# Counts loaded into TensorE's registers among the feature products, the score minimum ahead of the first node group, and the first pair's weights in halves

### What is the reference?

```python
def reference(x, src, dst, ...):                     # x is 1250 x 768, 20000 edges
    xn = _layernorm(x)
    # graph part: three attention layers of 4 heads with 192 columns
    x1 = relu(xn @ W_ah + b_ah)
    for W, a_s, a_d, b in layers:                    # self loops are added to the edges
        h = (x1 @ W).reshape(N, 4, 192)
        as_n, ad_n = (h * a_s).sum(-1), (h * a_d).sum(-1)
        e = leaky_relu(as_n[src] + ad_n[dst], 0.2)
        alpha = softmax of e over the edges with one dst
        xs.append(relu(segment_sum(alpha * h[src], dst) + b))
    gnn = relu(concat(xs) @ W_out + b_out)
    # mixing part: linear attention of 12 heads over the nodes, then a projection
    x = x + gnn + mix(xn)
    return x + ffn(_layernorm(x))                    # adapter with the best of 4 experts
```

### What was edited?

TensorE's twenty register loads of the counts are taken from the place ahead of the node groups and put one by one behind every second block of three matmuls, from feature product 10 on. On VectorE the conversion of the node numbers moves behind the second tile and the edge work behind the seventh; the DMAs of the edges, of `a_bc` and of the first half layers change places accordingly. ScalarE runs one square root on a constant before the first variance. The minimum of the scores (`low`) is taken ahead of the first node group in place of behind it; the copy of `ab` goes to ScalarE, and `acol`, `ncol` and the subtraction of the minimum to GpSimd. In the last group ScalarE takes the counts ahead of the turned tiles of the group before, and the waits on `turn_free` are set by bank. In the convolutions the first pair's weights are rounded and split in two halves, behind the first tile of `x1T`, and the first product waits for each half by itself.

```diff
--- before.py
+++ after.py
@@ -211,6 +211,7 @@
         stats = sb("stats", [P, 2, 2, 6])
         moments = sb("moments", [P, NT, 2])
         rstd, std, eps = sb("rstd", [P, NT]), sb("std", [P, NT]), sb("eps", [P, 1])
+        root = sb("root", [P, 1])
 
         x_in = [sem(f"x_in{i}") for i in range(6)]
         raw_in = [sem(f"raw_in{i}") for i in range(3)]
@@ -228,6 +229,7 @@
         ROWS = 2
         X1 = tuple((c, o) for c in range(len(CH)) for o in range(KT))
         XL = (8, 14, 2 * NT)
+        REACHED = 10
         TURNED = 13
         TURNS = ((6, 0, 4), (7, 4, 4), (6, 8, 2))
 
@@ -253,9 +255,6 @@
 
             x_rows(0)
             x_rows(1)
-            sp.dma_start(chunk_i[:, :], g["dst_c"]).then_inc(edges_in, 16)
-            sp.dma_start(src_i[:, :], g["src_t"]).then_inc(edges_in, 16)
-            sp.dma_start(dst_i[:, :], g["dst_t"]).then_inc(edges_in, 16)
             x_rows(2)
             x_rows(3)
             hidden_weights(0)
@@ -268,18 +267,21 @@
             x_rows(7)
             x_rows(8)
             x_rows(9)
+            sp.dma_start(chunk_i[:, :], g["dst_c"]).then_inc(edges_in, 16)
+            sp.dma_start(src_i[:, :], g["src_t"]).then_inc(edges_in, 16)
+            sp.dma_start(dst_i[:, :], g["dst_t"]).then_inc(edges_in, 16)
             for o in range(3, KT):
                 sp.wait_ge(raw_in[o % 3], 16)
                 hidden_weights(o)
+            for layer in range(ROWS):
+                sp.dma_start(a_bc[layer][:, :, :], g["a_gat"][layer].partition_broadcast(128)).then_inc(a_in, 16)
+            half_layer(0)
+            half_layer(1)
             sp.wait_ge(ends_ready, 1)
             sp.dma_start(g["dram_ends"].rearrange("e (c u) -> c e u", u=2), ends[:, :, :]).then_inc(ends_in, 16)
             sp.wait_ge(ends_in, 16)
             for k, row in enumerate((lowest_in, highest_in)):
                 sp.dma_start(row[:, :], g["dram_ends"][k].partition_broadcast(NT)).then_inc(ends_in, 16)
-            for layer in range(ROWS):
-                sp.dma_start(a_bc[layer][:, :, :], g["a_gat"][layer].partition_broadcast(128)).then_inc(a_in, 16)
-            half_layer(0)
-            half_layer(1)
             sp.wait_ge(reach_ready, 1)
             sp.dma_start(g["reach_row"][0:1, :], reach[:, :]).then_inc(reach_in, 16)
             sp.wait_ge(xt_full, 2 * NT)
@@ -311,13 +313,16 @@
                 pool.wait_ge(high_ready, o + 1)
                 nc.gpsimd.tensor_tensor(w_low[o][:, :, :], w_raw[o][:, :, :], w_high[o][:, :, :].bitcast(F32),
                                         ALU.subtract).then_inc(low_ready, 1)
+            pool.wait_ge(ab_taken, 1)
+            own.done(nc.gpsimd.tensor_copy(acol[:, :, :], ab[:, :, 0:HEADS].rearrange("p t h -> p h t")))
+            own.done(nc.gpsimd.tensor_scalar(ncol[:, :, :], acol[:, :, :], SLOPE - 1.0, None, ALU.mult))
+            pool.wait_ge(a_low, 1)
+            nc.gpsimd.tensor_scalar(abT[0:HEADS, :], abT[0:HEADS, :], low[:, :], None, ALU.subtract).then_inc(a_low, 1)
 
         @block.vector
         def _(dve):
             own = Counter(dve, dve_own)
             nc.vector.memset(eps[:, :], EPS).then_inc(eps_ready, 1)
-            dve.wait_ge(const_ready, 5)
-            own.done(nc.vector.tensor_copy(node_id[:, :], node_i[:, :]))
 
             def statistics(t):
                 dve.wait_ge(x_in[t % 6], 32 * (t // 6 + 1))
@@ -345,8 +350,10 @@
                 own.done(nc.vector.reciprocal(rstd[:, t:t + 1], std[:, t:t + 1]))
                 nc.vector.tensor_scalar(xN[:, t, :], xN[:, t, :], moments[:, t, 0:1], rstd[:, t:t + 1],
                                         ALU.subtract, ALU.mult).then_inc(xn_ready, 1)
-                if t == 2:
-
+                if t == 1:
+                    dve.wait_ge(const_ready, 5)
+                    own.done(nc.vector.tensor_copy(node_id[:, :], node_i[:, :]))
+                if t == 6:
                     dve.wait_ge(edges_in, 48)
                     own.done(nc.vector.tensor_copy(chunk_f[:, :], chunk_i[:, :]))
                     own.done(nc.vector.tensor_copy(src_f[:, 0:ET], src_i[:, :]))
@@ -396,18 +403,6 @@
                             else:
                                 own.done(last)
 
-            def lowest():
-                aT = abT[0:HEADS, :]
-                dve.wait_ge(at_ready, len(CH))
-                own.done(nc.vector.tensor_reduce(low[:, :], aT, axis=AX.X, op=ALU.min))
-                dve.wait_ge(ab_full, 1)
-                nc.vector.tensor_copy(ab[:, :, :], bank(7)[0:P, 0:NT * 2 * HEADS].rearrange("p (t h) -> p t h", t=NT))\
-                    .then_inc(ab_taken, 1)
-                dve.wait_ge(ab_taken, 1)
-                own.done(nc.vector.tensor_copy(acol[:, :, :], ab[:, :, 0:HEADS].rearrange("p t h -> p h t")))
-                own.done(nc.vector.tensor_scalar(ncol[:, :, :], acol[:, :, :], SLOPE - 1.0, None, ALU.mult))
-                nc.vector.tensor_scalar(aT, aT, low[:, :], None, ALU.subtract).then_inc(a_low, 2)
-
             def has_edge(w):
                 dve.wait_ge(ct_ready, 3 * (w + 1))
                 nc.vector.tensor_scalar(mask[:, w, :], ct[w % 2][:, :], 1.0, None, ALU.min).then_inc(mask_ready, 1)
@@ -419,6 +414,8 @@
             dve.reg_mov(units, 0)
             reached = [(dve.value_load(g["reach_row"][0:1, 2 * w:2 * w + 1], min_val=0, max_val=ET - 1),
                         dve.value_load(g["reach_row"][0:1, 2 * w + 1:2 * w + 2], min_val=1, max_val=ET)) for w in range(NT)]
+            dve.wait_ge(at_ready, len(CH))
+            nc.vector.tensor_reduce(low[:, :], abT[0:HEADS, :], axis=AX.X, op=ALU.min).then_inc(a_low, 1)
             for w in range(NT):
                 with dve.Fori(*reached[w], CE) as unit:
                     for e in range(CE):
@@ -429,9 +426,7 @@
                             .then_inc(hot_ready, 1)
                         nc.vector.tensor_scalar(hot_src[:, e, :], node_id[:, :], src_f[:, bass.ds(unit + e, 1)],
                                                 None, ALU.is_equal).then_inc(hot_ready, 1)
-                if w == 0:
-                    lowest()
-                else:
+                if w:
                     has_edge(w - 1)
             dve.wait_ge(wq_ready, 1)
             nc.vector.tensor_tensor(g["wq_low"][:, :, :], g["wq_raw"][:, :, :], g["wq_high"][:, :, :].bitcast(F32),
@@ -456,6 +451,7 @@
                                      bias=g["bah"][:, o:o + 1]).then_inc(x1_free, 1)
 
             act.wait_ge(eps_ready, 1)
+            nc.scalar.activation(root[:, :], eps[:, :], ACT.Sqrt)
             deviation(0)
             for t in range(NT):
                 if t + 1 < NT:
@@ -486,6 +482,9 @@
             for i, (c0, n) in enumerate(CH):
                 act.wait_ge(at_full, i + 1)
                 nc.scalar.activation(abT[:, c0:c0 + n], bank(4 + i)[0:2 * HEADS, 0:n], ACT.Copy).then_inc(at_ready, 1)
+            act.wait_ge(ab_full, 1)
+            nc.scalar.activation(ab[:, :, :], bank(7)[0:P, 0:NT * 2 * HEADS].rearrange("p (t h) -> p t h", t=NT), ACT.Copy)\
+                .then_inc(ab_taken, 1)
             act.wait_ge(wq_in, 16)
             nc.scalar.activation(g["wq_high"][:, :, :], g["wq_raw"][:, :, :], ACT.Copy).then_inc(wq_ready, 1)
 
@@ -497,13 +496,14 @@
                                          ACT.Copy).then_inc(turn_free, 1)
 
             for w in range(NT):
-                if w:
+                if 0 < w < NT - 1:
                     take_turned(w - 1)
                 if w >= 2:
                     act.wait_ge(mask_ready, w - 1)
                 act.wait_ge(ct_full, w + 1)
                 for c, (c0, n) in enumerate(CH):
                     nc.scalar.activation(ct[w % 2][:, c0:c0 + n], at_window(w, c)[0:P, 0:n], ACT.Copy).then_inc(ct_ready, 1)
+            take_turned(NT - 2)
             take_turned(NT - 1)
 
         @block.tensor
@@ -531,7 +531,18 @@
                 for k in range(KT):
                     last = split_matmul(nc, bank(4 + i % 3)[:, 0:n], (w_high[o][:, k, :], w_low[o][:, k, :]),
                                         (xnh[:, k, c0:c0 + n], xnl[:, k, c0:c0 + n]), k == 0, k == KT - 1)
+                    if i >= REACHED and k % 2 == 0:
+                        load_reach()
                 last.then_inc(x1_full, 1)
+
+            reached = []
+
+            def load_reach():
+                j = len(reached)
+                if j == 0:
+                    pe.wait_ge(reach_in, 16)
+                if j < 2 * NT:
+                    reached.append(pe.value_load(g["reach_row"][0:1, j:j + 1], min_val=j % 2, max_val=ET - 1 + j % 2))
 
             pe.wait_ge(const_ready, 5)
             for t in range(4):
@@ -584,20 +595,17 @@
                 for k in range(k0, k1):
                     at_bank, t0, n = TURNS[k]
                     if len(TURNS) * w + k >= 2:
-                        pe.wait_ge(turn_free, len(TURNS) * w + k - 1)
+                        pe.wait_ge(turn_free, len(TURNS) * w + (0, -1, 1)[k])
                     for t in range(n):
```

(33 more changed lines are left out.)

### Where does the old version spend its time?

How to read it: one execution, slowest core, us unless ns; L and a number is a source line. 1 busy time by engine, 2 the same in 40 slices (tenths; PEclk the granted TensorE clock), 3 DMA queues, 4 the chain that set the end, 5 groups by cost and what they waited for, 6 DMA issues and landing times.

```text
span 1456.1 us, 21073 instructions
## 1 busy us (share of the span) xinstructions
PE 1361.5 (94%) x8144; PEld 1271.3 (87%) x8144; DVE 1055.0 (72%) x1936; ACT 488.7 (34%) x810; POOL 36.6 (3%) x41
## 2 busy tenths in 40 slices
PE   4996999899999789799999999999999999999886
PEld 4973566899999689799999999999999999999875
DVE  6863999699999741477777677767767766778666
ACT  2310022334344420443432433243334324323372
POOL 2100000000000013000000000000000000000000
PEclk9998999999999899899999999999999999999998
DMA  8410000122221274710110120111011011104003
GB/s 219 164 68 0 2 0 0 69 69 86 87 86 54 69 226 125 225 68 1 36 39 16 54 73 1 68 36 38 1 68 49 26 47 42 56 0 136 4 1 106
DMA packets 23619, 91.59 MB, mean 63 GB/s; under 512 B 3681, under 2 KB 4864, under 8 KB 20589
## 3 DMA queue, kind: packets, MB, share of 16 engines
q1 hardware_dynamic: 22609, 88.07, 18.7%
q10 hardware_dynamic: 924, 2.30, 0.5%
HBM read 79.30 MB, written 11.06 MB: 62 GB/s over the span
## 4 chain that ended last, share of the span: by engine, by line
PE 51%; DVE 7%; ACT 1%; issue 1%; DVEq 0%
PE psum L1651 25%; PE psum L101 8%; PE psum L102 8%; PE psum L103 8%; DVE hN L1277 1%; PE psum L1665 1%; DVE prob L1261 1%; DVE prob L1255 1%; PE psum L1705 1%; DVE acc L1299 0%; DVE x1l L1284 0%; DVE wpl L1303 0%; DVE acc L1315 0%; PE psum L1720 0%; ACT prob L1482 0%
## 5 line engine op out<-in xcount | busy, mean ns | idle before, releaser
L1651 PE MATMUL psum<-hN,prob 125*125 125x193 f32 x2400 | 409.0, 327 | 1.5 <-DVE hN L1277 1.5
L1651 PEld LDWEIGHTS psum<-hN,prob 125*125 125x125 f32 x2400 | 395.4, 187 | 2.0 <-issue 1.8
L1482 ACT ACTIVATE prob<-prob,acol 125x1250 f32<-125x1250 f32 x120 | 160.9, 1341 | 381.4 <-DVE prob L1255 381.4
L1261 DVE SCALAR_TENSOR_TENSOR prob<-prob,cnt 125x1250 f32<-125x1250 f32 x120 | 174.7, 1455 | 56.3 <-ACT prob L1482 56.3
L1255 DVE SCALAR_TENSOR_TENSOR prob<-vrow,ncol,urow 125x1250 f32<-125x1250 f32 x120 | 181.9, 1515 | 9.5 <-PE psum L1651 9.5
L717 DVE CUSTOM_DVE_ANT_0 junk<-mask,arow 125x1250 bf16<-125x1250 uint8 x120 | 174.8, 1457 | 3.1
L101 PE MATMUL psum<-woh,xlh 128*125 128x384 f32 x360 | 127.6, 354 | 2.6 <-DVE acc L1299 2.6
L101 PE MATMUL psum<-wph,x1h 128*125 128x384 f32 x330 | 118.8, 360 | 10.5 <-DVE x1l L1284 9.2
L102 PE MATMUL psum<-wol,xlh 128*125 128x384 f32 x360 | 123.0, 342 | 0.0
L103 PE MATMUL psum<-woh,xll 128*125 128x384 f32 x360 | 122.3, 340 | 0.0
L605 PE MATMUL psum<-hot_src,hot_dst 125*125 125x418 bf16 x540 | 113.2, 362 | 2.6 <-DVE hot_src L430 2.6
(11 more groups left out here) (223 smaller groups left out, 2215.5 us busy)
## 6 DMA issues: line engine op xcount, KB each, us to landing
arow<-scratch_a SPq DMA_DIRECT2D x12, 625.0 KB, 4.0
urow<-scratch_uv SPq DMA_DIRECT2D x12, 625.0 KB, 4.1
vrow<-scratch_uv SPq DMA_DIRECT2D x12, 625.0 KB, 5.6
wq_raw<-in_w_qkv SPq DMA_DIRECT2D x6, 1152.0 KB, 6.8
wp_raw<-in_w_pair SPq DMA_DIRECT2D x6, 1152.0 KB, 7.4
wo_raw<-in_w_out SPq DMA_DIRECT2D x6, 1152.0 KB, 5.1
wl<-in_w_gat SPq DMA_DIRECT2D x4, 1152.0 KB, 7.0
xN<-in_x SPq DMA_DIRECT2D x10, 336.0 KB
```

Of the source, the lines that this page charges most:

```text
L1261: nc.vector.scalar_tensor_tensor(prob[n % RING][:, :], prob[n % RING][:, :], 1.0, cnt[:, n % NT, :], op0=ALU.min, op1=ALU.mult).then_inc(p ...
L1482: nc.scalar.activation(prob[n % RING][:, :], prob[n % RING][:, :], ACT.Exp, bias=acol[:, n // NT, n % NT:n % NT + 1]).then_inc(e_ready, 1)
L1651: last = nc.tensor.matmul(bank(t // 2)[0:P, 193 * (t % 2):193 * (t % 2) + 193], ring[:, t * P:(t + 1) * P], hN[i % 2][:, j, 193 * s:193 * ...
```

### How long did it take before?

| what | value |
|---|---|
| median of three runs | 1457.41 us |
| profiled execution, its own time | 1457.89 us |
| its span | 1456.1 us |
| TensorE matmuls, busy | 1361.5 us (94%) |
| VectorE, busy | 1055.0 us (72%) |
| ScalarE, busy | 488.7 us (34%) |
| GpSimd, busy | 36.6 us (3%) |

### What was expected?

TensorE, busy for 94% of the span, was taken as the bound, with gains where it stands still or waits for VectorE: 18.7 + 0.7 + 2.4 = 21.8 us, 1435.6; 1437 us for loads not wholly hidden, range 1431 to 1446.

### Faster or slower?

Faster: a run takes 1.3% less time than it did.

The changed kernel takes 1438.36 us (median of four runs, 1437.17 to 1438.90) against 1457.95 us before. The ratio is 0.9865, with a 95% interval from 0.9848 to 0.9882. Its profiled execution took 1438.01 us, with a span of 1436.0 us against 1456.1 us.

A forecast was written before the change was run, and what follows sets the result against it.

The forecast's parts named there:

- main cause: Ahead of the node groups: TensorE stands still 12.21 us loading twenty counts; loads behind each six matmuls should be hidden.
- the front: Up to the scores: first feature product 3.6 us earlier, edge work of about 1.9 us given back, net 1.7 us.
- the node groups: Hidden loads, score work leaving VectorE and fewer slow units: 18.7 us including the front's gain, plus 0.7 us at last evictions.
- the convolutions: First pair's weights in halves with the node tile between them: first product starts about 2.4 us earlier.
- loads that are not hidden wholly: Allowance for TensorE's register loads showing in part: forecast raised from 1435.6 to 1437 us.
- The way to a slower kernel: Each load drains TensorE, 0.65 us twenty times, 144 matmuls stay slow: 36 us lost, about 1471 us; slower 0.03.
- comes back at the seventh tile: Front: moved edge work costs its about 1.9 us again where TensorE waits for VectorE's tiles.
- count in full: Groups: 3.2 us of minimum, copies and subtraction leave VectorE's middle of the groups, all gained since groups run at VectorE's pace.
- The early part: Groups: VectorE's fourth unit starts near 119.5 instead of 133.96, 14.5 us earlier with the front's gain in it.
- The last 0.7 us of that term: Groups: perhaps 0.7 us gained at the last group's evictions.

### Why was the prediction right in its time, and where its steps missed?

The forecast was 1437 us (1431 to 1446) and 1438.36 us was measured. The main cause of the gain is the one that the prediction named: TensorE no longer stands still while it loads the counts, and this part alone took 12.8 us off. The sum behind the forecast came to 21.8 us; 19.6 us were gained. It gave 1.7 us to the front (all up to the scores of the nodes), 17.7 us to the node groups (the products that count the edges of ten groups of nodes) and 2.4 us to the convolutions; 3.45, 13.52 and 3.08 us came. Two terms were too small and one was too large by more, so part of the closeness is cancellation. The forecast also had 1.4 us on top of the sum for loads that are not hidden wholly, and the runs show no such cost: without them it would have been 1435.6 us, 2.8 us too low.

**Main cause: right.** TensorE's sequencer had loaded twenty counts into registers while TensorE had nothing to do, for 12.21 us ahead of the node groups. The prediction said that a load behind each six matmuls would be hidden by queued matmuls. It is: with the loads spread and nothing else changed the kernel took 1444.86 us against 1457.68 us, 12.8 us less, and the scores behind the feature products started no later than before (104.28 us against 104.62 us). With the loads put back ahead of the groups in the changed kernel it took 1449.04 us, 10.7 us more. The groups alone took 14.45 us less with only the loads spread: the idle stretch and, for some 2 us, the half-speed start behind it. Before the change the granted clock was 0.64 in the idle stretch, and VectorE's first units after it (a unit is the pair of one-hot operations for one column of edges) came at 1.04 us in place of 0.62 us. The Trainium skill, "Advanced Engine Details and Errata", section "Sequencer and Instruction Queues", says that the sequencer pushes engine instructions into a queue of the engine and executes control instructions itself, and gives TensorE a queue of 64 entries. The unchanged start of the scores agrees with it.

**The way to a slower kernel did not occur.** It had each load drain TensorE and hold the products at the slow step. In the changed kernel the matmuls of feature products 10 to 17, among which the loads stand, still start 0.19 us apart, and the granted clock over them is 1.00.

**Front: the step that failed is that the edge work "comes back at the seventh tile".** The edge work is the 1.9 us in which VectorE converts and reduces the edge lists. The prediction took 3.6 us for the first product and gave back 1.9 us for the edge work, net 1.7 us. The first product came 3.18 us earlier and the scores 3.45 us earlier: hardly anything was given back. VectorE's normalising of a tile takes 2.3 us where GpSimd's subtraction for the weights starts together with it, as it does for most of these tiles, and 0.68 us without. The edge work moved one normalising behind GpSimd's operation, so the 1.9 us were paid by 1.6 us saved; TensorE's turns of the tiles, 4.57 us apart, came 4.72 us apart there, once. With the edge work and its DMAs at their old place the kernel took 1441.11 us, and the scores started 3.20 us later. No run takes the table load or the conversion of the node numbers by itself; in the traces the first turn of a tile comes 1.74 us earlier (8.61 against 10.35 us), ahead of any edge work, and the fourth 3.18 us earlier.

**Groups: the step that failed is that the score work leaving VectorE would "count in full".** The score work is the minimum of the scores, their copies and the subtraction of the minimum. The prediction gave the groups, with the last evictions, 17.7 us apart from the front; they gained 13.52 us. The early part was right: VectorE's fourth unit came at 117.99 us against 133.96 us, 15.97 us earlier, of which 3.44 us are the front's; 12.8 us had been forecast for the rest and 12.5 us came. What was missed is where the work went. GpSimd's multiplication and subtraction took 2.50 and 4.27 us, held one VectorE operation for 3.44 us in place of 0.24 us, stopped TensorE for 2.94 us, and were followed by units at the slow clock. With that work on ScalarE, which had nothing to do there, the groups took 132.67 us against 137.77 us, and the kernel 1434.96 us. That is 18.62 us less than before the change in the groups, where 17.7 us had been forecast: the sum was near for score work that disturbs nobody. Left whole on VectorE as before, with only the loads spread, the groups took 136.84 us, with a stop of TensorE of 2.61 us and slow units behind it. Moving the score work to GpSimd therefore brought nothing that shows: one stop was traded for another of much the same size. The Trainium skill, "SBUF — State Buffer", section "SBUF: two separate sides", says that GpSimd and VectorE, when VectorE works in a two-port mode or with two inputs from SBUF, share one pair of ports as an exclusive lock: whichever operation starts first has the pair for its whole duration, and the other blocks. The numbers agree in part: GpSimd's multiplication took 2.50 us beside a busy VectorE and 1.22 us where VectorE fell idle just before its end, its subtraction 4.27 us and 3.46 us; but most of VectorE's operations passed beside GpSimd's undisturbed. That the lock is the mechanism is the page's statement; the runs show that the pause goes with GpSimd's operations.

The last 0.7 us of that term, for taking the counts ahead of the turned tiles in the last group, have no run of their own. From the last product of the last group to the attention's first product it took 7.63 us before and 7.47 us in the trace of the changed kernel, but 6.93 to 6.94 us in the four other traces that have this part, which is the 0.7 us.

**Convolutions: right.** The first pair's weights are rounded and split in halves, so that TensorE's first product need not wait for all of them. 2.4 us were forecast for the earlier first product, and 2.44 us came. The stretch up to the aggregation gained 3.08 us; the other 0.64 us are not the change's. TensorE's waits in it are the same before and after, and it took 36.85 us from the first product on with whole weights too, in the kernel with only the loads spread, against 36.82 us in the changed kernel and 37.46 us before. The granted clock over the first 6 us of the products was 0.70 in those two and 0.59 before. With the weights rounded whole again the kernel took 1441.47 us, 3.1 us more.

**Left open:** why attention and projection, with the same code, took between 313.5 and 315.6 us in seven traces. No run was made on it. The clock explains it in part at most: over this stretch it was 0.97 in both traces below 314 us and 0.96 in three of the others, but two traces at 0.97 took 315.2 and 315.5 us. It is the reason why differences of the whole time below 2 us were read from landmarks here.

### What carries over to other kernels?

Register loads in a sequencer are cheap where the engine behind it has work queued, and cost their full time, here 0.61 us each and a clock step, where it has none: put them among long matmul runs ahead of the loop that needs them. When small work is moved off a busy VectorE, look at which engine is idle and what its operations do to VectorE's: ScalarE took the work without a stop of TensorE here, and GpSimd gave the gain back. An idle stretch also hides other work, so the spread loads that were worth 12.8 us alone were worth 10.7 us on top of the other parts (in the groups themselves 14.45 and 8.93 us).

### What did the runs show of the hardware that was not expected?

- GpSimd's operations and VectorE's delay each other very unevenly. In the changed kernel fourteen one-hot operations of VectorE from 115.89 us on, all but the first beside GpSimd, passed at nearly their usual 0.24 and 0.53 us, with at most 0.44 us for one of the short ones, and then one took 3.44 us. It was the same unit in each of the three traces where the score work was on GpSimd and the loads were spread (3.43 to 3.44 us). The runs do not show why that one.
- Which of the two engines pays goes with a tenth of a microsecond. Where, in the seven traces, VectorE's normalising started 0.11 to 0.13 us ahead of GpSimd's subtraction for the weights, it kept its 0.68 us and the subtraction took 2.22 to 2.25 us; where it was ahead by 0.03 to 0.05 us only, the normalising took 2.29 to 2.32 us and the subtraction 1.83 to 1.86 us. A pair of each kind in the changed kernel:

```profile
18.43 0.68 DVE L351 TENSOR_SCALAR xN<-xN,moments,rstd 125x768 f32<-125x768 f32 x1
18.56 2.23 POOL L314 TENSOR_TENSOR wah_low<-wah_raw,wah_high 128x768 fp32r<-128x768 f32 x1 [13.08 <-ACT wah_high L445]
...
29.68 2.29 DVE L351 TENSOR_SCALAR xN<-xN,moments,rstd 125x768 f32<-125x768 f32 x1
29.72 1.84 POOL L314 TENSOR_TENSOR wah_low<-wah_raw,wah_high 128x768 fp32r<-128x768 f32 x1 [5.47 <-ACT wah_high L445]
```

- The same stop of TensorE does not always cost clock. Over 116 to 140 us the changed kernel had a granted clock of 0.93; with the edge work at its old place, and the same stop of 2.94 us, it stayed at 1.00, also over the same stretch of its own groups (119.2 to 143.2 us), and the groups took 135.96 us in place of 137.77 us. With the weights whole the clock fell again, to 0.93, and the groups took 137.26 us. These lines show busy time of each engine in that stretch, with the granted clock as the third value from the end, first of the changed kernel:

```profile
116.00:140.00 24.00, 20.84 (x95) 11.46 (x94) 23.06 (x64) 2.22 (x2) 7.39 (x3) 0.93 0.02 3
```

And of the kernel with the edge work at its old place:

```profile
116.00:140.00 24.00, 20.24 (x99) 10.70 (x98) 22.28 (x59) 2.89 (x3) 7.38 (x3) 1.00 0.02 3
```
